# Stores on ScalarE's queue, spread weight loads and a swapped last product in an attention and FFN layer

## The edit

Four things change together. The output stores leave SyncE's program; ScalarE issues each one itself, after waiting for its own scaling to be complete. The first four ring loads of a pair, which were issued in a row behind the weight load of step 0, are issued one each in steps 0 to 3; the loads of the next input tiles move out of the first FFN product, tile `b + 2` to its end and tile `a + 2` into the second product. In the first pair the sums of the first product (`x1_sums`) are formed between the additions of the third output projection, and the statistics of that tile move to steps 4 to 7. In the last pair the block products run in the order m3, m5, m7, m1, m2, m4, m6 instead of m3, m5, m7, m1, m6, m2, m4; m4 adds to both tiles and m6 to one half of the second tile only, so tile `a` is finished before m6, and its four scalings and stores come ahead of those of tile `b`.

```diff
+def order(p):
+    return ("m3", "m5", "m7", "m1", "m6", "m2", "m4") if p + 1 < NP else ("m3", "m5", "m7", "m1", "m2", "m4", "m6")
...
                 for o in range(13):
                     load_fc(p, o + 3)
-                    if o == 0:
-                        for m in range(4):
-                            load_ring(p, m)
-                    if p >= 1 and o in (5, 7, 9, 11):
-                        j = (o - 5) // 2
-                        store_y(a - 2, j)
-                        store_y(b - 2, j)
-                    if p + 1 < NP and o in (6, 8, 10, 12):
-                        j = (o - 6) // 2
-                        if j >= 1:
-                            if p >= 1:
-                                load_x(a + 2, j - 1)
-                            load_x(b + 2, j - 1)
...
+                    if o < 4:
+                        load_ring(p, o)
                 if p + 1 < NP:
-                    if p >= 1:
-                        load_x(a + 2, 3)
-                    load_x(b + 2, 3)
+                    for j in range(4):
+                        load_x(b + 2, j)
...
                 for m in range(4, 28 if p + 1 < NP else 24):
                     load_ring(p, m)
+                    if 1 <= p < NP - 1 and 5 <= m < 9:
+                        load_x(a + 2, m - 5)
...
             def norm2(p, j, ab, parts=1):
...
                     e.activation(out=xi, in_=xi, func=AF.Identity, scale=lnc[:, c0 + 14:c0 + 15],
                                  bias=lnc[:, c0 + 15:c0 + 16]).then_inc(s["ac_y"], 1)
+                    e.wait_ge(s["ac_y"], 8 * p + (2 * j + ab if p + 1 < NP else 4 * ab + j) + 1 + i)
+                    a_ = i * 1024 // parts
+                    e.dma_start(out=yv[:, 4 * t + j, a_:a_ + 1024 // parts], in_=xi
+                                ).then_inc(s["ys_%d%d" % (t % 2, j)], 16)
...
                         wo_out(t, i)
-                        if i % 2 == 1:
+                        if i % 2 == 1 and t != 2:
                             stats1(t, i // 2)
-                        if (t, i) in ((2, 1), (b, 5)) and (t, p) != (1, 0):
+                        if p >= 1 and (t, i) == (b, 5):
                             x1_sums(p, 0)
-                        if t == 2 and i in (3, 5, 7):
-                            x1_sums(p, i // 2)
+                        if t == 2 and i in (0, 2, 3, 5):
+                            x1_sums(p, (0, 2, 3, 5).index(i))
...
+                    if p == 0 and 4 <= o < 8:
+                        stats1(2, o - 4)
...
+            p, a, b = NP - 1, NT - 2, NT - 1
             for j in range(4):
-                stats2(NP - 1, j)
+                add_in(p, "m4", j)
+                for ab in range(2):
+                    e.wait_ge(s["ve_pj"], add_number(p, "m4", j, ab))
+                    if ab:
+                        e.wait_ge(s["ac_y"], 8 * (p - 1) + 2 * j + ab + 1)
+                    bn("ve_b2", lc2(a + ab, j), xr[(a + ab) % 4][:, j * 1024:(j + 1) * 1024], 0)
...
+            for j in range(4):
+                add_in(p, "m6", j)
+                e.wait_ge(s["ve_pj"], add_number(p, "m6", j, 0))
+                bn("ve_b2", lc2(b, j), xr[b % 4][:, j * 1024:(j + 1) * 1024], 1)
```

More of the change, by code:

```diff
@@ L170 @@
 NP = NT // 2
-PRODUCTS = ("m3", "m5", "m7", "m1", "m6", "m2", "m4")
 FC_PLACE = {"p1": 0, "p2": 1, "p3": 2, "p5": 3, "p7": 4, "p6": 5, "p4": 6}
@@ L177, with add_number, last_add @@
 SUMS = {"m5": 0, "m7": 16, "m1": 32, "m6": 48, "m2": 64}
[L180 to L190, removed]
+def order(p):
+    return ("m3", "m5", "m7", "m1", "m6", "m2", "m4") if p + 1 < NP else ("m3", "m5", "m7", "m1", "m2", "m4", "m6")
+def add_number(p, m, j, i):
+    ps = order(p)
+    return 48 * p + 4 * sum(len(ADDS[o]) for o in ps[:ps.index(m)]) + j * len(ADDS[m]) + i + 1
+def last_add(p, m, j, i):
     ab, dh, _ = ADDS[m][i]
-    out = 0
-    for o in PRODUCTS[:PRODUCTS.index(m)]:
+    ps, out = order(p), 0
+    for o in ps[:ps.index(m)]:
         for n, (ab2, dh2, _) in enumerate(ADDS[o]):
             if (ab2, dh2) == (ab, dh):
-                out = add_number(o, j, n)
+                out = add_number(p, o, j, n)
     return out
@@ L296, in product_bank @@
         def product_bank(p, m, j):
-            return bk(p, (6 if m in ("m3", "m7", "m6") else 2) + j)
+            i = order(p).index(m)
+            return bk(p, (6 if i % 2 == 0 and (i < 6 or p + 1 == NP) else 2) + j)
         pkt = pt[:, 0:128].bitcast(BF16)
@@ L416, in load_ring @@
                     e.wait_ge(s["pe_kb"], 112 * p + 4 * (m - 3))
-                a = PLACE[PRODUCTS[m // 4]] * 8192 + m % 4 * 2048
+                a = PLACE[order(p)[m // 4]] * 8192 + m % 4 * 2048
                 e.dma_start(out=ring[m % 4], in_=wpj_s[:, a:a + 2048]).then_inc(s["pr%d" % (m % 4)], 16)
@@ L422, in load_wo @@
                 e.dma_start(out=wo[:, a:a + 2048], in_=wo_s[:, a:a + 2048]).then_inc(s["wo_l%d" % half], 16)
[L424 to L429, removed]
             for g in range(NS + 2):
@@ L528, in _ @@
                     load_fc(p, o + 3)
-                    if o == 0:
-                        for m in range(4):
-                            load_ring(p, m)
-                    if p >= 1 and o in (5, 7, 9, 11):
-                        j = (o - 5) // 2
-                        store_y(a - 2, j)
-                        store_y(b - 2, j)
-                    if p + 1 < NP and o in (6, 8, 10, 12):
-                        j = (o - 6) // 2
-                        if j >= 1:
-                            if p >= 1:
-                                load_x(a + 2, j - 1)
-                            load_x(b + 2, j - 1)
[L542 to L548, removed]
-                if p + 1 < NP:
-                    if p >= 1:
-                        load_x(a + 2, 3)
-                    load_x(b + 2, 3)
+                    if o < 4:
+                        load_ring(p, o)
+                if p + 1 < NP:
+                    for j in range(4):
+                        load_x(b + 2, j)
+                else:
+                    for j in range(4):
+                        e.wait_ge(s["ys_0%d" % j], 16 * 3)
+                    for i in range(2):
+                        a4 = PLACE["m6"] * 8192 + i * 4096
+                        e.dma_start(out=wpl[:, i * 4096:(i + 1) * 4096], in_=wpj_s[:, a4:a4 + 4096]
+                                    ).then_inc(s["wpl"], 16)
                 for m in range(4, 28 if p + 1 < NP else 24):
                     load_ring(p, m)
+                    if 1 <= p < NP - 1 and 5 <= m < 9:
+                        load_x(a + 2, m - 5)
                     if p + 1 < NP:
@@ L565, in _ @@
                             load_wo(i // 4, i % 4)
[L566 to L573, removed]
             for i in range(2):
@@ L711, in _ @@
                         x1(t, j)
-            for j in range(4):
-                for t in (NT - 2, NT - 1):
-                    rstd(8 * (NP - 1) + 2 * j + t % 2 + 1, lc2(t, j), "ve_a2", "gp_v2", "gp_nr", "gp_r2")
+            for t in (NT - 2, NT - 1):
+                for j in range(4):
+                    rstd(8 * (NP - 1) + 4 * (t % 2) + j + 1, lc2(t, j), "ve_a2", "gp_v2", "gp_nr", "gp_r2")
         @block.tensor
@@ L936, in out_proj @@
                     elif t > 0:
-                        e.wait_ge(s["ve_pj"], 48 * (p - 1) + add_number("m6", i, 0))
+                        e.wait_ge(s["ve_pj"], add_number(p - 1, "m6", i, 0))
                     elif i < 2:
@@ L979, in fc_first @@
                 elif o == 1 and p >= 1:
-                    e.wait_ge(s["ve_pj"], 48 * (p - 1) + add_number("m4", 1, 1))
+                    e.wait_ge(s["ve_pj"], add_number(p - 1, "m4", 1, 1))
                 elif o == 1:
@@ L1011, in bank_free @@
                     if j < 2 and p >= 1:
-                        e.wait_ge(s["ve_pj"], 48 * (p - 1) + add_number("m4", 2 + j, 1))
+                        e.wait_ge(s["ve_pj"], add_number(p - 1, "m4", 2 + j, 1))
                     elif j < 2:
@@ L1022, in bank_free @@
                 else:
-                    before_it = {"m7": "m3", "m1": "m5", "m6": "m7", "m2": "m1", "m4": "m2"}[m]
-                    e.wait_ge(s["ve_pj"], 48 * p + add_number(before_it, j, len(ADDS[before_it]) - 1))
+                    i = order(p).index(m)
+                    before_it = order(p)[5 if i == 6 and p + 1 < NP else i - 2]
+                    e.wait_ge(s["ve_pj"], add_number(p, before_it, j, len(ADDS[before_it]) - 1))
             def product(p, m, js):
-                i = PRODUCTS.index(m)
-                last = m == "m4" and p + 1 == NP
+                i = order(p).index(m)
+                last = i == 6 and p + 1 == NP
                 for k in range(16):
@@ L1074, in _ @@
                 product(p, "m3", (1, 2, 3))
-                for m in ("m5", "m7", "m1", "m6", "m2"):
+                for m in order(p)[1:6]:
                     product(p, m, (0, 1, 2, 3))
             for j in range(4):
-                product(NP - 1, "m4", (j,))
```

(46 more changed lines are left out.)

## What the kernel has to compute

```python
# x: (16, 2048, 1024); W_*: fake-quantised to 8 bits, with LoRA of rank 16
def reference(x):
    a = gla(x @ Wq, x @ Wk, x @ Wv, log_sigmoid(x @ Wgk1 @ Wgk2 + bgk2) / 16)   # 4 heads, chunks of 64
    a = rms(a) * g_norm_w * silu(x @ Wg)
    x = layernorm(x + a @ Wo)
    h = gelu(x @ Wfc.T + b_fc)             # 1024 -> 4096, "first FFN product"
    return layernorm(x + h @ Wproj.T + b_proj)   # 4096 -> 1024, "second FFN product"
```

## Baseline

| | |
|---|---|
| time, median of 3 runs | 1954.7 us (1953.51 to 2004.38) |
| time of the profiled execution | 1951.83 us |
| its span on the slowest core | 1949.4 us |
| TensorE busy | 1892.0 us (97%) |
| VectorE, ScalarE, GpSimd busy | 65%, 45%, 33% |
| granted TensorE clock, mean | 0.993 |
| one GELU of 128x512 on ScalarE (L1202) | 0.81 us |
| one copy of 128x512 on ScalarE (L1210) | 0.60 us |
| one 512 KB store on SyncE's queue, to issue (L428) | 0.33 us |
| one 512 KB output store, issue to landing | 7.8 us (median) |

### Profiler output for the unedited kernel

How to read it: one execution, slowest core, us unless ns; L and a number is a source line. 1 busy time by engine, 2 the same in 40 slices (tenths; PEclk the granted TensorE clock), 3 DMA queues, 4 the chain that set the end, 5 groups by cost and what they waited for, 6 DMA issues and landing times.

```text
span 1949.4 us, 35065 instructions; the slowest of 8 cores (1934.0 to 1949.4 us)
## 1 busy us (share of the span) xinstructions
PE 1892.0 (97%) x9279; PEld 855.1 (44%) x9279; DVE 1261.8 (65%) x2212; ACT 885.5 (45%) x1398; POOL 640.0 (33%) x883
## 2 busy tenths in 40 slices
PE   7999999999999999999999999999999999999997
PEld 3444444444444444444434444444444444444443
DVE  2567777778877777765455584756556566465584
ACT  3566765667676667652225500472013730127402
POOL 3323222225445554543290000290012810026401
PEclk9999999999999999999999999999999999999999
DMA  9956563548755564669935488385963759726653
GB/s 156 174 164 171 170 194 108 147 141 234 216 174 166 169 171 136 171 173 221 211 100 177 142 204 245 126 267 172 272 148 117 231 196 243 203 52 217 197 160 119
DMA packets 211308, 343.79 MB, mean 176 GB/s; under 512 B 113216, under 2 KB 148288, under 8 KB 208896
## 3 DMA queue, kind: packets, MB, share of 16 engines
q1 hardware_dynamic: 207216, 320.16, 56.8%
q0 software_dynamic: 3904, 21.40, 6.7%
HBM read 270.36 MB, written 67.11 MB: 173 GB/s over the span
## 4 chain that ended last, share of the span: by engine, by line
PE 82%; DMA 7%; issue 3%; DVE 2%; SPq 2%; POOL 2%; ACT 1%; DVEq 0%; ACTq 0%; POOLq 0%
PE r L745 11%; PE r L865 10%; PE r L1050 9%; PE r L841 9%; PE r L956 9%; PE o L1050 5%; PE o L956 4%; PE r L947 4%; DMA wts<-wfc_s 3%; PE psc L1050 2%; PE pt L1050 2%; PE r L915 2%; PE pt L956 2%; PE psc L956 2%; PE o L895 2%
## 5 line engine op out<-in xcount | busy, mean ns | idle before, releaser
L674 POOL TENSOR_SCALAR lnc<-lnc 128x1 f32<-128x1 f32 x64 | 15.2, 237 | 739.2 <-DVE lnc L1448 528.5
L865 PE MATMUL r<-wts,mem 128*128 128x512 bf16 x1024 | 243.8, 381 | 4.5 <-DMA cols<-bfc 3.0
L841 PE MATMUL r<-wts,mem 128*128 128x512 bf16 x1000 | 236.2, 379 | 0.0
L745 PE MATMUL r<-mem,wts 128*128 128x512 bf16 x1008 | 227.7, 379 | 3.6 <-ACT mem L1142 1.9
L656 POOL TENSOR_SCALAR cols<-cols 128x1 f32<-128x1 f32 x128 | 29.4, 230 | 465.1 <-ACT mem L1151 461.7
L1403 DVE SCALAR_TENSOR_TENSOR mem<-mem,cols,r 128x512 bf16<-128x512 bf16 x224 | 157.2, 743 | 29.2 <-PE r L915 28.6
L610 POOL TENSOR_SCALAR mem<-mem,cols 128x128 bf16<-128x128 bf16 x240 | 146.2, 620 | 51.8 <-DVE mem L1286 40.0
L1188 ACT ACTIVATE wts<-mem,lnc 128x1024 bf16<-128x1024 f32 x24 | 29.4, 1239 | 285.9 <-POOL lnc L680 266.1
L1050 PE MATMUL r<-mem,wts 128*128 128x512 bf16 x512 | 152.6, 379 | 0.0
L745 PEld LDWEIGHTS r<-mem,wts 128*128 128x128 bf16 x1008 | 98.5, 98 | 122.4 <-issue 4.5
L841 PEld LDWEIGHTS r<-wts,mem 128*128 128x128 bf16 x1000 | 97.6, 98 | 116.2 <-issue 0.2
(11 more groups left out here) (190 smaller groups left out, 3594.0 us busy)
## 6 DMA issues: line engine op xcount, KB each, us to landing
wts<-wfc_s SPq DMA_DIRECT2D x64, 896.0 KB, 6.6
mem<-wpj_s SPq DMA_DIRECT2D x108, 512.0 KB, 4.7
mem<-WfcT SPq DMA_DIRECT2D x64, 512.0 KB, 4.8
mem<-WpjT SPq DMA_DIRECT2D x64, 512.0 KB, 4.5
og_s<-mem SPq DMA_DIRECT2D x128, 128.0 KB, 4.8
wts<-wo_s SPq DMA_DIRECT2D x32, 512.0 KB, 8.9
mem<-xin SPq DMA_DIRECT2D x24, 512.0 KB, 7.9
y<-mem SPq DMA_DIRECT2D x24, 512.0 KB, 7.8
```

Source lines behind the costliest of these rows:

```text
L745: mm = e.matmul(out=dst[:], lhsT=wt[:, o * 1024 + k * 128:o * 1024 + (k + 1) * 128], rhs=xT[t % 2][:, k * 512:(k + 1) * 512], start=(k == ...
L841: mm = e.matmul(out=R[0][:], lhsT=x0[:, k * 512 + c * 128:k * 512 + (c + 1) * 128], rhs=wv[:, h * 4096 + k * 512:h * 4096 + (k + 1) * 512] ...
L865: mm = e.matmul(out=R[1][:], lhsT=x0[:, k * 512 + c * 128:k * 512 + (c + 1) * 128], rhs=wg[:, h * 4096 + k * 512:h * 4096 + (k + 1) * 512] ...
```

## Measured

Change in run time: -1.2%.

The changed kernel took 1930.31 us (median of 4 runs, 1929.21 to 1931.84) against 1953.51 us before (median of 3 runs; 1954.11 with a fourth of 2004.38): 23.2 us less, a ratio of 0.9881 with a 95% interval of 0.9861 to 0.9900. Some executions, the one of 2004.38 us among them, ran with a lower TensorE clock on one die and are left out of the comparisons, so that of one experiment only two executions remain.

The account below looks back on a forecast made before the run. TensorE is busy for 97% of the span, so only its gaps, half-clock products and the tail can be won. 11 + 5 + 2 - 3 = 15 us off 1954.7 gives 1940, put at 1941 for x loads, range 1934 to 1953.

Parts of the forecast that it names:

- ring loads in one row: First FFN product: spreading four ring loads over four steps recovers about 9 of 12.4 us waits and 2 us lost clock.
- The sums of the first pair: Before the first pair's first FFN product: forming sums ahead of the statistics recovers most of 4.0 us plus clock, 5 us.
- what the rest of the change is worth: Tail, stores and x loads: 2 us gained at the tail, 3 us charged for stores, 1940 raised to 1941 for x loads.
- the prediction's two terms: First FFN product: 11 us from spreading the ring loads and 5 us from forming the first pair's sums earlier.
- the end: Tail: with m6 last, one addition per token block follows instead of two, but m4's work queues in front; 2 us gain.
- the charge of 3 us for ScalarE's 24 issues: FFN loop: 24 stores issued by ScalarE should still fit its 6.05 us step with little room; 3 us charged.
- the strongest way to be slower: FFN loop: a store with its wait takes ScalarE over 1.5 us, steps grow about 0.8 us, 24 lose 20 us; 1959 us.
- the three gains: Ring loads spread, 11 us; first pair's sums formed earlier, 5 us; new order of last products in the tail, 2 us.
- the 1 us set aside for x loads that meet ring loads: Moved x loads now meet the ring loads; for this the forecast of 1940 us was put at 1941.

## Review

### Why the prediction fell short

**The main cause of the gain: ring loads in one row had made the weights of the first FFN product late.** Before, SyncE issued four 512 KB ring loads (2 MB, weights of the second product) between two 896 KB loads of the first product's weights, at the start of each pair. On the profiled core TensorE waited for weights in eight gaps, 12.4 us in all and up to 4.0 us at a time, of which 2.0 us were left after. With the four put back in a row and all else changed, the kernel took 1943.6 us instead of about 1930: 13 us (uncertain by 6 to 7), the largest part of the 23. The prediction named this cause, and put it at 11 us.

**The sums of the first pair: 7 us, put at 5.** These are the sums of quarters that VectorE forms for TensorE ahead of the first FFN product. With only these put back behind the layernorm statistics the kernel took 1937.6 us. The wait of 4.0 us is the same on all cores, and the matmuls behind it ran at half clock: the product grew from 95.5 to 101.4 us on the mean core (the mean of the eight cores), so 1.9 us come on top of the wait.

**The step that failed: what the rest of the change is worth.** For the new order of the last products, the stores on ScalarE and the moved x loads (those of the next input tiles) the prediction had 2 us of gain, 3 us of charge and 1 us set aside, 2 us lost in all. With only the ring loads spread and the sums formed earlier the kernel took 1939.6 us, about 15 us less than before, where the prediction's two terms make 16. The whole change, measured beside it, took 1931.1 us: the rest gives 8.5 us. Three terms of it were wrong.

**First, the end: 4.5 us, put at 2.** In the last pair the block product m6 of the second FFN product now runs behind m4, and the prediction held that VectorE's additions and statistics of m4 would still queue in front of those of m6. They do, but they begin 14.3 us ahead of TensorE's end instead of 6.8:

```profile
1904.32 0.75 DVE L1508 SCALAR_TENSOR_TENSOR mem<-r,cols,mem 128x512 f32<-128x512 f32 x1 [8.45 <-PE r L1027]
```

```profile
1929.90 0.73 DVE L1527 SCALAR_TENSOR_TENSOR mem<-r,cols,mem 128x512 f32<-128x512 f32 x1
```

(after, then before). They are also shorter: per token block two additions, two statistics and one aggregate take 2.57 us (from addition to addition after: 1906.94, 1909.52, 1912.09), where two aggregates made it 3.2 (before: 1933.43, 1936.62, 1939.79). So m4 is done 4 us before TensorE ends, and VectorE ends 3.3 instead of 6.3 us behind TensorE. TensorE's wait of 1.08 us for VectorE to empty a bank, which the last product had before, is gone with the new order; the last pair's second product fell from 99.8 to 98.6 us. The order of the last products was not changed alone in any run; the 4.5 us are read from the traces, where they come on every core, with the stores already on ScalarE.

**Second, the charge of 3 us for ScalarE's 24 issues.** The prediction found that an issue of 0.33 us still fits into ScalarE's step of 6.05 us (from one scaling of the second layernorm to the next) with 5.07 us busy, and charged 3 us all the same, with no wait that would make them. In the trace the issue falls into 0.7 us of waiting for VectorE that was there anyway, and the step between two scalings stays at 6.05 us. What the stores on ScalarE did cost lies at the end of the kernel, which the prediction did not charge: with only the stores moved the tail behind TensorE grew from 12.7 to 14.0 us, and the kernel ran at a ratio of 0.9998 (0.9975 to 1.0021). The case named as the strongest way to be slower, 1959 us by longer ScalarE steps, did not come. Its sum was also off: it set 20 us against a gain of 16 where the three gains make 18, and by the figures 5.07 and 6.05 a step grows by 0.8 us only when the store takes about 1.8 us, not 1.5. The Trainium skill, "DMA: Bandwidth & Descriptors", section "Issuing engines are not separate DMA queues", says that transfers run on the same 16 DMA engines whichever engine starts them, so that issuing from several saves only the time of initiating; the kernel's time agrees, by that ratio. The landing of a single store does not: it fell from 7.8 to 2.9 us with the queue, and there the measurement decides.

**Third, the 1 us set aside for x loads that meet ring loads.** The three second products did grow by 1.1 us on the mean core (256.8 to 257.9), but not by x loads: with only the ring loads and the sums changed, and the x loads where they were, they took 258.8 us, and with the x loads alone put back 257.9 (1932.8 and 1933.8 us for the kernel). What makes them longer stays open. Nothing was put down for the stores and x loads that no longer stand between the weight loads of the first product; with them gone, the first products of the second and third pair took 2.6 us less on the mean core (97.7 and 97.9 against 96.3 and 96.7, one profile each).

The losses of 13 and 7 us when a part is put back and the 4.5 us at the end make 24.5 us, close to the 23 measured, but that proves little: the same two parts taken alone gave 15 us and not 20. The intervals, about 5 to 7 us to either side, allow both. Some of the miss lies in the half clock. On the slowest core of each profile the four first products took 407.0 us before and 385.7 after: 14.3 us of waits and 7.0 us of slower matmuls went, where the prediction had 12 us for waits and 4 us for lost clock.

The metric adds to this. Late weights hit the cores unevenly, and other cores in other executions. Ring loads in a row cost the mean core 5 to 6 us and the slowest 12 to 13; the late sums, which are the same on all cores, cost the mean core 5 to 7 and the slowest about 7. The prediction read the gaps of one core in one execution, and a cause that moves between cores is paid at the worst of eight.

The half clock was seen behind longer waits, though not behind each. TensorE's granted clock, by stretch in the kernel before on its slowest core (us, busy us of TensorE's matmuls and weight loads, VectorE, ScalarE and GpSimd, PEclk, DMA share, GB/s):

```profile
990.00:995.40 5.40, 5.40 (x26) 2.45 (x25) 3.51 (x8) 0.00 (x0) 5.25 (x3) 1.00 0.00 0
...
1000.40:1007.30 6.90, 6.90 (x20) 2.55 (x21) 0.69 (x1) 0.60 (x1) 6.60 (x4) 0.62 0.00 0
1007.30:1012.00 4.70, 4.70 (x23) 2.16 (x22) 2.93 (x5) 3.43 (x4) 4.70 (x2) 1.00 0.01 3
```

After 3.96 us without a matmul the clock averaged 0.62 of full speed over 6.9 us, then 1.00 again; the first groups of four took 1.9 us instead of 1.03, and started 1.66 to 1.71 us apart instead of 0.86. Behind waits of 1.3 to 1.7 us in the same profile they took 1.03. The Trainium skill, "TensorE: Matmul & The Clock Gate", section "What's actually happening", states that the clock has only two levels, 1.2 and 2.4 GHz, and that idling leads to the lower; the spacing of the groups agrees with half speed. Length alone does not tell: on another core of the same profile a wait of 2.07 us brought it (granted clock 0.51 in the 3 us behind it), while in the kernel with the ring loads put back in a row, a wait of 3.69 us on the profiled core was followed at full speed:

```profile
1504.91 1.02 PE L933 MATMUL r<-mem,wts 128*128 128x512 bf16 x4 [3.69 <-DMA wts<-wfc_s]
```

### What to carry to other kernels

Where one queue feeds an engine that works without a break, look at what is issued between two of its loads: a row of loads that are not needed yet delays the one that is. Spread one per step, the four ring loads here landed in 6.3 instead of 10.6 us and the needed weights in 4.9 instead of 7.1. Price a wait by its length and the half-clock matmuls that may follow it, and where the metric is the slowest of eight cores, ask whether the wait is the same on all of them or moves between cores; the second kind cost the slowest core 12 to 13 us here and the mean core 5 to 6. An issue on another engine should be looked up in that engine's timeline at every place where it is made: inside a wait of 0.7 us the 0.34 us of an issue cost nothing, and at the end of the kernel, where ScalarE itself was on the path, the tail grew by 1.3 us. When parts of a change are tried, put each back into the whole and also try them alone: the two need not give the same sum.

### What the hardware showed unexpectedly

An output store of 512 KB landed in 7.8 us (median) from SyncE's queue and in 2.9 us from ScalarE's, with only the stores moved:

```profile
wts<-wfc_s SPq DMA_DIRECT2D x64, 896.0 KB, 6.1
...
y<-mem ACTq DMA_DIRECT2D x24, 512.0 KB, 2.9
```

Before, the weight loads took 6.6 us in the same view. The stores became 2.7 times as quick to land and the kernel no faster (a ratio of 0.9998, 0.9975 to 1.0021). What makes a store on SyncE's queue slower was not tested.
